# A four-layer graph network on one Trainium2 core: the first layer's ReLU made in two halves, with a wait for each

## The chip, the cores and the metric

The kernel runs on 1 core of one Trainium2 chip. The metric is the device time of one execution in microseconds (us); lower is better. Below, PE is TensorE, PEld its weight loads, ACT ScalarE, DVE VectorE, POOL GpSimd and SP SyncE.

## What is computed

Four graph layers run over 12500 nodes with 32 features and 400000 edges sorted by destination. Each layer is added to `x` after a layer norm and a ReLU. The change touches only the first, whose core in the reference is

```python
fwd_in = jnp.concatenate([x_future, x_past, edge_attr], axis=1)
flow_fwd = _mlp(fwd_in, W1f, b1f, W2f, b2f)          # relu(relu(h @ W1 + b1) @ W2 + b2)
fwd_agg = jax.ops.segment_sum(flow_fwd, future, num_segments=x.shape[0])
bwd_in = jnp.concatenate([x_past, x_future, edge_attr], axis=1)
flow_bwd = _mlp(bwd_in, W1b, b1b, W2b, b2b)
bwd_agg = jax.ops.segment_sum(flow_bwd, past, num_segments=x.shape[0])
```

So every edge passes through two small networks: 80 inputs (32 + 32 + 16), 64 hidden values and 32 outputs each.

## The kernel before

In the first stage the edges are cut into **spans** (49; `SPANS`). Inside a span they are sorted by the block of 128 nodes their source lies in, so that a span has 98 **cells** of 128 edges, one for each block. Four cells are a **unit** (`UNIT`), so a span has 25 units, 0 to 24, the last with two cells (`cells_in`). The stage thus has 1225 units, and nearly all of its work is the code for one unit, written once for each engine in a function `period` and kept in step by semaphores. The spans after the first are written out four at a time in a loop, and the last four behind it.

For unit `u` each engine does the following, in this order.

- **PE** (`period`): `first_layer(u)` multiplies the stacked first-layer weights by the 512 columns of `tall` into `p_hidden` (L1092; 128 rows, since both networks' 64 hidden values are stacked). `gather(u + 1)` transposes the next unit's records into `p_tall` (L1085). Where the unit has a **chunk** to place (640 edges of a coming span, in about every second unit) come `count` (L1041, L1034) and `take_near` (L1057). `second_layer(u)` puts the bias into `p_flow` (L1098) and then multiplies each cell's 128 columns of `hidden` by `w2` (L1101, one instruction a cell in the program, two passes each in the trace). `look_up(u + 2)` writes source rows into `p_tall` (L1073); it waits for ACT's copy of `tall` out of the same bank. `add_up(u - 1)` sums the finished flows of the unit before (L1119, L1123, L1124).
- **ACT** (`period`): `activate(u)` makes `hidden` from `p_hidden` with ReLU and a bias per partition (L905), `copy_tall(u + 1)` empties `p_tall` (L911), `copy_taken` is there in units with a chunk (L924), then `copy_flow(u)` (L943, L944), `copy_src(u + 2)` (L917) and `copy_counts(u - 1)` (L952, twice).
- **DVE** (`period`): `add_bwd(u - 2)` (L831, L832, L835) waits for PE's `add_up(u - 2)`; then `split(u - 1)` (L815, L818, L821), whose last piece `add_up(u - 1)` waits for, `hot_rows` (L781), `from_hots` and `to_hots` (L790, L800), and the placing of chunks (L745 to L751, L729, L737).

`reach(engine, semaphore, value)` is the wait used everywhere. The two in question are, on ACT and PE:

```python
nc.scalar.activation(hidden[q][:, 0:width], p_hidden[:, 0:width], ACT.Relu, bias=b1[:, 0:1]).then_inc(a_hidden, 1)
reach(pe, a_hidden, j + 1)      # in second_layer, between the bias and the first cell
reach(pe, a_tall, j)            # in look_up, j being that of unit u + 2
```

The stages behind (a small network on the nodes, and the three other layers) use none of this.

Of the kernel before, what the change touches and what calls it, by code (L numbers as in the profile page):

```python
# [11 lines left out]
ACT = mybir.ActivationFunctionType  # L12
AX = mybir.AxisListType.X

P = 128
# [38 lines left out]
def build(nc, a, out, n_nodes, n_edges):  # L54
# [48 lines left out]
    with ctx:  # L103
        def sb(name, shape, dt=F32, c=ctx):
            return c.enter_context(nc.sbuf_tensor(name, shape, dt))

        def ps(name, shape, c):
            return c.enter_context(nc.psum_tensor(name, shape, F32))
# [11 lines left out]
        def reach(eng, s, value):  # L120
            if not isinstance(value, int) or value > 0:
                eng.wait_ge(s, value)
# [141 lines left out]
        with ExitStack() as c:  # L264
# [4 lines left out]
            middle = sb("middle", [P, NC], c=c)  # L269
# [4 lines left out]
            b1 = sb("b1", [P, 1], c=c)  # L274
# [146 lines left out]
            hidden = [sb(f"hidden{q}", [P, WIDE], c=c) for q in range(2)]  # L421
# [11 lines left out]
            p_hidden = ps("p_hidden", [P, BANK], c)  # L433
# [27 lines left out]
            def cells_in(u):  # L461
                return min(UNIT, NB - u * UNIT)

            class Span:

                def __init__(self, j, i=None):
# [97 lines left out]
            with nc.Block() as block:  # L564
# [335 lines left out]
                def _(act):  # L900
                    def activate(z, u):
                        q = (z.k + u) % 2
                        reach(act, s_hidden, z.s * UNITS + (u + 1))
                        width = cells_in(u) * P
                        nc.scalar.activation(hidden[q][:, 0:width], p_hidden[:, 0:width], ACT.Relu, bias=b1[:, 0:1]).then_inc(a_hidden, 1)  # L905

                    def copy_tall(z, u):
                        q = (z.k + u) % 2
# [67 lines left out]
                    def period(z):  # L976
                        after = z.next()
                        for u in range(UNITS):
                            activate(z, u)
                            if u + 1 < UNITS:  # L980
                                copy_tall(z, u + 1)
                            elif not z.last:
                                copy_tall(after, 0)
                            for which, m in z.chunks_at(u):
                                if m < which.chunks:
                                    copy_taken(which, m)
                                else:
                                    copy_held(which)
                            reach(act, s_flow, z.s * UNITS + (u + 1))
                            for which, m in z.chunks_at(u):  # L990
                                if m < which.chunks:
                                    copy_near(which, m)
                            if not z.last and u == z.turn_at:
                                copy_turned(after)
                            if u == 1 and not z.first:
                                copy_node(z.before())
                            copy_flow(z, u)
                            if u + 2 < UNITS:
                                copy_src(z, u + 2)
                            elif not z.last:  # L1000
                                copy_src(after, u + 2 - UNITS)
                            if u >= 1 or not z.first:
                                copy_counts(*ago(z, u - 1))
                            if u == 0 and not z.first:
                                copy_wide(z.before())
                            if after.next().there and u == 2:
                                fill(after.next())
# [19 lines left out]
                def _(pe):  # L1027
# [66 lines left out]
                    def second_layer(z, u):  # L1094
                        q = (z.k + u) % 2
                        j = z.s * UNITS + u
                        reach(pe, a_flow, j)
                        nc.tensor.matmul(p_flow[:, 0:cells_in(u) * 2 * D], ones[0:PARTS, :], b2[:, 0:cells_in(u), :].rearrange("o t f -> o (t f)"), start=True, stop=False)  # L1098
                        reach(pe, a_hidden, j + 1)
                        for i in range(cells_in(u)):  # L1100
                            last = nc.tensor.matmul(p_flow[:, i * 2 * D:(i + 1) * 2 * D], hidden[q][:, i * P:(i + 1) * P], w2[:, :],  # L1101
                                                    start=False, stop=i == cells_in(u) - 1)
                        last.then_inc(s_flow, 1)
# [34 lines left out]
                    def period(z):  # L1138
                        after = z.next()
                        for u in range(UNITS):  # L1140
                            first_layer(z, u)
                            if u + 1 < UNITS:
                                gather(z, u + 1)
                            elif not z.last:
                                gather(after, 0)
                            for chunk in z.chunks_at(u):
                                count(*chunk)
                            reach(pe, a_flow, z.s * UNITS + u)
                            pe.sem_inc(d_turn, 1)
                            for which, m in z.chunks_at(u):  # L1150
                                if m < which.chunks:
                                    reach(pe, a_near, which.n(m))
                                    take_near(which, m)
                            if not z.last and u == z.turn_at:
                                turn(after)
                            if u == 1 and not z.first:
                                node(z.before())
                            second_layer(z, u)
                            if u + 2 < UNITS:
                                look_up(z, u + 2)  # L1160
                            elif not z.last:
                                look_up(after, u + 2 - UNITS)
                            if u >= 1 or not z.first:
                                add_up(*ago(z, u - 1))
# [164 lines left out]
        with ExitStack() as c:  # L1329
            w_stack = sb("g_w1", [TALL, P], c=c)  # L1330
            w2, b1, b2 = sb("g_w2", [P, 2 * D], c=c), sb("g_b1", [P, 1], c=c), sb("g_b2", [1, CHUNK, 2 * D], c=c)
# [13 lines left out]
            hidden = sb("g_hidden", [P, 2, BANK], c=c)  # L1345
# [3 lines left out]
            p_hidden = c.enter_context(nc.psum_tensor("g_p_hidden", [P, 2, BANK], F32))  # L1349
# [812 lines left out]
```

## Time and profile before

| | |
|---|---|
| median of 3 runs | 9564.93 us (9561.23 to 9577.19) |
| the profiled execution's own time | 9568.45 us |
| its span | 9566.6 us |
| busy share of the span: PE, PEld, DVE, ACT, POOL | 87%, 73%, 71%, 47%, 34% |
| mean granted TensorE clock | 0.946 |
| the stage of the change | 217 to 5615 us |
| first layer's activation, L905 | 1225 times, 831.4 us |
| second layer's cells, L1101 | 9604 weight loads, 1176.0 us |

A row of the timeline gives the start in us from the span's start, the duration in us, engine, line, operation, what is written and read, and how many instructions were merged into the row; in brackets stands how long the engine was idle ahead of it and what released it. A weight load's row (PEld) shows when its matmul could begin. "Lines" are those of the kernel before; those of the changed kernel are 4 to 5 higher.

### The profile page before, as it was taken

The numbers are of one execution on the slowest core, as the hardware profiler recorded it, in microseconds if no ns is written. First come the engines' busy times: TensorE is split into PE (matmuls) and PEld (weight loads), VectorE is DVE, ScalarE is ACT, GpSimd is POOL, SyncE is SP. The second block draws the span as 40 slices with busy tenths as digits, with TensorE's granted clock in tenths as the row PEclk, the third lists the DMA queues.
The fourth block names the chain that finished last, engine by engine and source line by source line (L and its number), as shares of the span: only waits on it lengthen the run. The fifth ranks groups of instructions, "written<-read, shape, count | busy, mean of one in ns | idle before, by whom it ended". The sixth has DMA issues, their size and how long they took to land. (4 is left out here: it accounts for less than half of the span.)

```text
span 9566.6 us, 291402 instructions
## 1 busy us (share of the span) xinstructions
PE 8299.2 (87%) x92591; PEld 6971.1 (73%) x92591; DVE 6779.3 (71%) x16661; ACT 4474.9 (47%) x10911; POOL 3252.5 (34%) x3133
## 2 busy tenths in 40 slices
PE   1999999999999999999999955777775896998797
PEld 0777777777777777777777733666665896996797
DVE  5898989999998989999899845999998001001100
ACT  0677777777777777777777731222222000000000
POOL 0666666666666666666566500000000000000000
PEclk9999999999999999999999976999998998997898
DMA  5676666676666666666667522333332886883686
GB/s 142 176 191 179 189 180 181 180 187 183 187 182 177 190 178 184 188 182 184 180 183 193 154 53 64 113 113 113 113 113 84 263 294 204 281 294 132 214 295 232
DMA packets 1216586, 1704.01 MB, mean 178 GB/s; under 512 B 397357, under 2 KB 931869, under 8 KB 1212702
## 3 DMA queue, kind: packets, MB, share of 16 engines
q1 hardware_dynamic: 959896, 1472.75, 52.0%
q10 hardware_dynamic: 155458, 135.01, 5.4%
q0 software_dynamic: 100000, 81.80, 2.9%
q8 instruction: 532, 8.72, 0.4%
q14 instruction: 700, 5.73, 0.2%
HBM read 1272.19 MB, written 416.81 MB: 177 GB/s over the span
## 5 line engine op out<-in xcount | busy, mean ns | idle before, releaser
L704 POOL DMA_INDIRECT records<-raw,to_row x3125 | 3251.5, 1040 | 2169.3 <-DVE to_row L751 1286.2
L1101 PE MATMUL p_flow<-w,hidden 128*128 128x64 f32 x9604 | 1344.8, 283 | 73.4 <-ACT hidden L905 17.4
L952 ACT ACTIVATE counted<-p_count 128x512 fp8e4<-128x512 f32 x2401 | 1365.7, 616 | 20.4 <-PE p_count L1119 10.6
L1101 PEld LDWEIGHTS p_flow<-w,hidden 128*128 128x128 f32 x9604 | 1176.0, 193 | 254.4 <-ACT hidden L905 165.8
L1124 PE MATMUL p_fwd<-parts 128*96 128x272 bf16 x4802 | 1336.5, 279 | 0.0
L1119 PE MATMUL p_count<-parts,from_hot 128*128 128x256 bf16 x4802 | 1311.6, 273 | 6.5 <-DVE parts L821 4.4
L1092 PE MATMUL p_hidden<-tall,w_stack 80*128 80x512 f32 (+1 forms) x2450 | 1253.1, 592 | 39.2 <-issue 39.2
L1085 PEld LDWEIGHTS p_tall<-identity,rec 128*80 128x80 f32 x4802 | 554.2, 119 | 671.6 <-issue 664.3
L1123 PE MATMUL p_bwd<-parts,from_hot 128*128 128x113 bf16 x4802 | 1030.7, 215 | 0.0
L905 ACT ACTIVATE hidden<-p_hidden,b 128x512 f32<-128x512 f32 x1225 | 831.4, 679 | 373.3 <-PE p_hidden L1092 356.0
L831 DVE TENSOR_TENSOR total<-p_bwd,total 128x388 f32<-128x388 f32 x1225 | 677.4, 553 | 309.1 <-PE p_fwd L1124 228.6
L800 DVE TENSOR_TENSOR parts<-offset_b,info 128x1088 bf16<-128x1088 bf16 x1225 | 868.0, 709 | 0.0
L1868 PE MATMUL l_p_got<-l_hp,l_src_hot 128*128 128x32 bf16 x14406 | 418.7, 177 | 460.0 <-DVE l_src_hot L1756 459.7
L1868 PEld LDWEIGHTS l_p_got<-l_hp,l_src_hot 128*128 128x128 bf16 x14406 | 386.1, 96 | 545.0 <-DVE l_src_hot L1756 371.5
L1085 PE MATMUL p_tall<-identity,rec 128*80 128x128 f32 x4802 | 735.7, 274 | 0.5 <-issue 0.5
L1762 DVE TENSOR_TENSOR l_to_hot<-offset_b,l_info 128x3808 bf16<-128x3808 bf16 x343 | 728.1, 2123 | 0.0
L911 ACT ACTIVATE tall<-p_tall 80x512 f32<-80x512 f32 x1225 | 702.7, 574 | 4.9 <-PE p_tall L1085 4.9
L1880 PE MATMUL l_p_sum<-l_to_hot,l_parts 128*96 128x272 bf16 x4802 | 673.1, 296 | 16.7 <-ACT l_wide L1844 12.6
L2035 PE MATMUL l3a_p_wide<-l3a_piece,l3a_parts 128*97 128x272 fp8e4 x4802 | 569.5, 280 | 96.2 <-DVE l3a_parts L195 96.2
L1124 PEld LDWEIGHTS p_fwd<-parts 128*96 128x96 bf16 x4802 | 598.1, 125 | 59.2
L2035 PE MATMUL l_p_wide<-l_piece,l_parts 128*97 128x272 fp8e4 x4802 | 568.3, 280 | 83.3 <-DVE l_parts L195 83.3
L943 ACT ACTIVATE parts<-p_flow 128x256 bf16<-128x256 f32 x1225 | 461.3, 377 | 366.0 <-PE p_flow L1101 363.8
(224 smaller groups left out, 14887.5 us busy)
## 6 DMA issues: line engine op xcount, KB each, us to landing
dst_row<-in_dst SPq DMA_DIRECT2D x625, 320.0 KB
l_piece<-counts SPq DMA_DIRECT2D x343, 476.0 KB
l3a_piece<-counts SPq DMA_DIRECT2D x343, 476.0 KB, 4.4
l3b_piece<-counts SPq DMA_DIRECT2D x343, 476.0 KB, 4.4
counts<-counted SPq DMA_DIRECT2D x1176, 136.0 KB
l_src_row<-src_rows SPq DMA_DIRECT2D x343, 448.0 KB, 3.9
src_row<-src_rows SPq DMA_DIRECT2D x1176, 128.0 KB
rec<-records SPq DMA_DIRECT2D x49, 2550.0 KB, 10.9
```

Source lines behind the costliest of these rows:

```text
L704: nc.gpsimd.indirect_dma_start(out=records[z.k], out_offset=bass.IndirectOffsetOnAxis(ap=to_row[z.k][:, m, t:t + 1], axis=0), in_=raw[r][: ...
L800: nc.vector.tensor_tensor(parts[q][:, 0:cells_in(u), 0:WINDOW].rearrange("p b (n w) -> p b n w", w=2), offset_b[:, :].rearrange("p (n w) - ...
L905: nc.scalar.activation(hidden[q][:, 0:width], p_hidden[:, 0:width], ACT.Relu, bias=b1[:, 0:1]).then_inc(a_hidden, 1)
L952: nc.scalar.activation(counted[r][:, 2 * n:2 * n + 2, 0:MAIN], p_count[n][:, :].rearrange("p (b w) -> p b w", b=2), ACT.Copy, saturate=Tru ...
L1085: last = nc.tensor.transpose(p_tall[0:FEED, i * P:(i + 1) * P], rec[z.k][:, i, u * REC:u * REC + FEED], identity[:, :])
L1092: nc.tensor.matmul(p_hidden[:, 0:width], w_stack[:, :], tall[q][:, 0:width], start=True, stop=True).then_inc(s_hidden, 1)
L1101: last = nc.tensor.matmul(p_flow[:, i * 2 * D:(i + 1) * 2 * D], hidden[q][:, i * P:(i + 1) * P], w2[:, :], start=False, stop=i == cells_in ...
L1119: counting = nc.tensor.matmul(p_count[i // 2][:, (i % 2) * MAIN:(i % 2 + 1) * MAIN], from_hot[q][:, i, :], parts[q][:, i, 0:MAIN], start=T ...
L1123: nc.tensor.matmul(p_bwd[:, i * TAILED:(i + 1) * TAILED], from_hot[q][:, i, :], parts[q][:, i, tailed], start=True, stop=True)
L1124: last = nc.tensor.matmul(p_fwd[0:ALL, 0:WINDOW], parts[q][:, i, forward], parts[q][:, i, 0:WINDOW], start=u == 0 and i == 0, stop=u == UN ...
L1868: last = nc.tensor.matmul(p_got[q][:, i * D:(i + 1) * D], src_hot[q][:, i * P:(i + 1) * P], hp[:, u * TURN + i, m * D:(m + 1) * D], start= ...
L2035: last = nc.tensor.matmul(p_wide[k][0:SPLIT, 0:WINDOW], parts[:, q * PIECE + b, :], piece[q][:, b, :], start=q == 0 and b == 0, stop=q == ...
```

## The change

`activate` makes two activations of half a unit each in place of one of the whole unit, and each raises `a_hidden`. In `second_layer` the first half of the cells (two of four, or one of two in unit 24) waits for the first of them, the second half for the second. Nothing else is changed.

```diff
+            def halves(u):
+                middle = cells_in(u) // 2 * P
+                return slice(0, middle), slice(middle, cells_in(u) * P)
+
...
                     def activate(z, u):
                         q = (z.k + u) % 2
                         reach(act, s_hidden, z.s * UNITS + (u + 1))
-                        width = cells_in(u) * P
-                        nc.scalar.activation(hidden[q][:, 0:width], p_hidden[:, 0:width], ACT.Relu, bias=b1[:, 0:1]).then_inc(a_hidden, 1)
+                        for at in halves(u):
+                            nc.scalar.activation(hidden[q][:, at], p_hidden[:, at], ACT.Relu, bias=b1[:, 0:1]).then_inc(a_hidden, 1)
...
                         nc.tensor.matmul(p_flow[:, 0:cells_in(u) * 2 * D], ones[0:PARTS, :], b2[:, 0:cells_in(u), :].rearrange("o t f -> o (t f)"), start=True, stop=False)
-                        reach(pe, a_hidden, j + 1)
                         for i in range(cells_in(u)):
+                            if i % (cells_in(u) // 2) == 0:
+                                reach(pe, a_hidden, j * 2 + (i // (cells_in(u) // 2) + 1))
                             last = nc.tensor.matmul(p_flow[:, i * 2 * D:(i + 1) * 2 * D], hidden[q][:, i * P:(i + 1) * P], w2[:, :],
                                                     start=False, stop=i == cells_in(u) - 1)
```

On PE, a unit without a chunk stood so before, from the transposes to `add_up` (a row is an instruction of the program, with the semaphores it waits for):

```order
L1085 MATMUL p_tall<-identity,rec 80x128
L1098 MATMUL p_flow<-b,ones 128x256 [waits act_flow]
L1101 MATMUL p_flow<-w,hidden 128x64 [waits act_hidden]
L1101 MATMUL p_flow<-w,hidden 128x64 x3
L1073 MATMUL p_tall<-hp,src_hot 128x32 [waits act_tall,dve_hot]
L1073 MATMUL p_tall<-hp,src_hot 128x32 x11
```

and stands so now:

```order
L1089 MATMUL p_tall<-identity,rec 80x128
L1102 MATMUL p_flow<-b,ones 128x256 [waits act_flow]
L1106 MATMUL p_flow<-w,hidden 128x64 [waits act_hidden]
L1106 MATMUL p_flow<-w,hidden 128x64
L1106 MATMUL p_flow<-w,hidden 128x64 [waits act_hidden]
L1106 MATMUL p_flow<-w,hidden 128x64
L1077 MATMUL p_tall<-hp,src_hot 128x32 [waits act_tall,dve_hot]
L1077 MATMUL p_tall<-hp,src_hot 128x32 x11
```

No matmul has moved; the third cell has a wait of its own. On ACT, a unit with a chunk stood so before:

```order
L952 ACTIVATE counted<-p_count 128x2x256 [waits pe_counted]
L905 ACTIVATE hidden<-p_hidden,b 128x512 [waits pe_hidden]
L911 ACTIVATE tall<-p_tall 80x512 [waits pe_tall]
L924 ACTIVATE taken<-p_rank,room 128x98 [waits pe_behind,dve_rank]
L934 ACTIVATE raw<-p_flow 128x5x32 [waits d_raw1,pe_flow]
```

and stands so now:

```order
L956 ACTIVATE counted<-p_count 128x2x256 [waits pe_counted]
L909 ACTIVATE hidden<-p_hidden,b 128x256 [waits pe_hidden]
L909 ACTIVATE hidden<-p_hidden,b 128x256
L915 ACTIVATE tall<-p_tall 80x512 [waits pe_tall]
L928 ACTIVATE taken<-p_rank,room 128x98 [waits pe_behind,dve_rank]
L938 ACTIVATE raw<-p_flow 128x5x32 [waits d_raw1,pe_flow]
```

Both halves stand ahead of the copy of `tall`, and the second waits for nothing but the first.

## Rows read from the trace of the kernel before

**Rows 1.** The page: busy time of each engine with its share and instructions.

```profile
PE 8299.2 (87%) x92591; PEld 6971.1 (73%) x92591; DVE 6779.3 (71%) x16661; ACT 4474.9 (47%) x10911; POOL 3252.5 (34%) x3133
```

**Rows 2.** Windows, the stage of the change.

```profile
core 0: us, PE busy (x) PEld busy (x) DVE busy (x) ACT busy (x) POOL busy (x), PEclk, DMA share, GB/s
217.00:5615.00 5398.00, 5246.62 (x56677) 4125.90 (x56677) 4904.58 (x14385) 3968.52 (x9966) 3246.53 (x3120) 0.99 0.66 179
```

**Rows 3.** Waits of weight loads, whole span: us in total, times, longest.

```profile
PEld p_flow L1101 <- ACT hidden L905: 165.8, 494, 0.5
```

**Rows 4.** Waits of matmuls, whole span.

```profile
PE p_flow L1101 <- ACT hidden L905: 17.4, 50, 0.4
```

**Rows 5.** Timeline, weight loads, unit 5 and the head of unit 6.

```profile
3121.22 0.30 PEld L1092 LDWEIGHTS p_hidden<-tall,w_stack 80*128 80x128 f32 x2
...
3122.72 0.09 PEld L1098 LDWEIGHTS p_flow<-b,ones 3*128 3x128 bf16 x1 [0.19 <-issue]
3123.13 0.97 PEld L1101 LDWEIGHTS p_flow<-w,hidden 128*128 128x128 f32 x8 [0.32 <-ACT hidden L905]
3123.96 0.46 PEld L1073 LDWEIGHTS p_tall<-hp,src_hot 128*128 128x128 bf16 x12
...
3125.37 0.30 PEld L1092 LDWEIGHTS p_hidden<-tall,w_stack 80*128 80x128 f32 x2
...
3127.43 0.09 PEld L1098 LDWEIGHTS p_flow<-b,ones 3*128 3x128 bf16 x1
3127.65 0.97 PEld L1101 LDWEIGHTS p_flow<-w,hidden 128*128 128x128 f32 x8
```

**Rows 6.** Timeline, ScalarE, unit 5.

```profile
3122.39 0.69 ACT L905 ACTIVATE hidden<-p_hidden,b 128x512 f32<-128x512 f32 x1 [0.26 <-PE p_hidden L1092]
3122.98 0.58 ACT L911 ACTIVATE tall<-p_tall 80x512 f32<-80x512 f32 x1
3124.27 0.39 ACT L943 ACTIVATE parts<-p_flow 128x256 bf16<-128x256 f32 x1 [0.72 <-PE p_flow L1101]
3124.55 0.38 ACT L944 ACTIVATE flow<-p_flow 128x256 f32<-128x256 f32 x1
```

**Rows 7.** Groups by shape: busy us, mean ns of one, idle before.

```profile
L905 ACT ACTIVATE hidden<-p_hidden,b 128x256 f32<-128x256 f32 x49 | 23.2, 473 | 1.0 <-PE p_hidden L1092 1.0
```

**Rows 8.** Timeline, all engines, one late unit of two cells.

```profile
5495.07 0.60 PE L1085 MATMUL p_tall<-identity,rec 128*80 128x128 f32 x4
...
5495.27 0.47 ACT L905 ACTIVATE hidden<-p_hidden,b 128x256 f32<-128x256 f32 x1
...
5495.71 0.59 ACT L911 ACTIVATE tall<-p_tall 80x512 f32<-80x512 f32 x1
...
5496.42 0.25 PEld L1073 LDWEIGHTS p_tall<-hp,src_hot 128*128 128x128 bf16 x7
```

**Rows 9.** Timeline, matmuls of the second and third cell in add_up.

```profile
3124.65 0.27 PE L1119 MATMUL p_count<-parts,from_hot 128*128 128x256 bf16 x1
...
3124.93 0.27 PE L1119 MATMUL p_count<-parts,from_hot 128*128 128x256 bf16 x1
```

**Rows 10.** Timeline, VectorE, head of unit 6 and split of unit 19.

```profile
3125.77 0.56 DVE L831 TENSOR_TENSOR total<-p_bwd,total 128x388 f32<-128x388 f32 x1 [0.24 <-PE p_fwd L1124]
...
3183.95 0.42 DVE L821 TENSOR_TENSOR parts<-left,parts 128x256 bf16<-128x256 f32 x1
```

**Rows 11.** Timeline, first weight load of add_up in unit 19.

```profile
3184.78 0.10 PEld L1119 LDWEIGHTS p_count<-parts,from_hot 128*128 128x128 bf16 x1
```

**Rows 12.** Timeline, all engines, unit 23 of a span.

```profile
3199.99 0.69 ACT L905 ACTIVATE hidden<-p_hidden,b 128x512 f32<-128x512 f32 x1
...
3200.11 0.09 PEld L1098 LDWEIGHTS p_flow<-b,ones 3*128 3x128 bf16 x1 [0.19 <-issue]
...
3200.58 0.37 ACT L911 ACTIVATE tall<-p_tall 80x256 f32<-80x256 f32 x1
...
3200.73 0.97 PEld L1101 LDWEIGHTS p_flow<-w,hidden 128*128 128x128 f32 x8 [0.54 <-ACT hidden L905]
```

## The prediction, made before the changed kernel was run

> **What bounds the kernel now.** I read the page first: PE is busy 87% of the span, DVE 71%, ACT 47% [rows 1]. A share over the whole span mixes stages, so the windows come next. The stage of the change lasts 5398 us; in it PE is busy 5247 us (97%), DVE 4905 (91%) and ACT 3969 (74%), at a granted clock of 0.99, which is the level of 2.4 GHz nearly throughout [rows 2]. So this stage is PE's, with DVE close behind. The rest of the span has nothing of the change in it.
>
> The waits then say where PE stands idle: its weight loads waited 494 times for the first layer's activation, 165.8 us together [rows 3]; in 50 of these places the matmul row shows a wait too, and those are the long ones [rows 4]. The timeline of two neighbouring units shows which units these are. In a unit without a chunk PE goes from the transposes straight to the bias (L1098, 3122.72) and has to wait until 3123.13 for the first cell (L1101); the activation ran from 3122.39 to 3123.08 [rows 5, 6]. In the next unit, with a chunk, PE has other work between, and the first cell follows the bias by 3127.65 - 3127.43 = 0.22 us, with no wait. So 0.22 is what the bias itself takes, and of the 0.41 us in the first unit only 0.19 is a real wait. From L1092 to the next L1092 the unit without a chunk takes 3125.37 - 3121.22 = 4.15 us [rows 5].
>
> **What the change removes.** The first cell waits for half an activation. The stage has 49 activations of 256 columns already (unit 24), of 473 ns, against 0.69 us for 512 [rows 6, 7]. The first half would end at 3122.39 + 0.47 = 3122.86, and with the 0.05 us that pass now from ACT's end to PE's start (3123.08 to 3123.13) the first cell could start at 2.91. The bias lets it start at 3122.72 + 0.22 = 3122.94. So the bias decides, and the whole 0.19 us is gone at L1101.
>
> **Does the third cell wait?** Eight passes take 3123.96 - 3123.13 = 0.83 us, so two cells take 0.42, and the third would start at 3123.36. The second half starts on ACT some time after the first. No row shows two activations with a bias back to back, so this is the unknown price, and I bound it. Below: two of 256 columns without a bias start 4.55 - 4.27 = 0.28 us apart [rows 6]. Above: the 256-column activation with its bias is followed by the next one 0.44 us later, but there the copy waited for transposes that ended at 5495.67, 0.04 before it, so ACT may have been free earlier [rows 8]. Between the two: the 512-column one starts 0.59 us before its follower and lasts 0.69, so the follower starts 0.10 before its end; L943, of 0.39 us, and L944, 0.28 behind it, give 0.11 [rows 6]. Hence 0.47 - 0.10 = 0.37, which I take. The second half then ends at 3122.39 + 0.37 + 0.47 = 3123.23 and is seen at 3.28, 0.08 before the third cell wants it. No wait there. The second wait itself costs PE nothing, since `add_up` has such a wait ahead of its third cell, and L1119 of the third follows that of the second at 3124.93 - 3124.65 = 0.28 us, one of its own durations [rows 9].
>
> **What the change adds.** ACT needs 0.37 + 0.37 = 0.74 us where it needed 0.59, so `copy_tall` starts 0.15 us later, and behind it stands PE's `look_up`, which waits for it and which now wants to start 0.19 us earlier. It would want 3123.96 - 0.19 = 3123.77. The copy starts at 3122.39 + 0.74 = 3123.13 and ends, after 0.58, at 3.71; the one late place where PE waits for exactly this shows 5496.42 - (5495.71 + 0.59) = 0.12 us from the copy's end to the look-up [rows 8]. That gives 3123.83: look-up starts 0.13 us earlier than now, not 0.19. A third of the gain turns into a new wait. What follows the copy on ACT in this unit is L943, with 0.72 us of idle time before it, and that hides the 0.15.
>
> The Trainium skill puts a rule against this split. ScalarE: Activation LUTs, section "What ACT_TABLE_LOAD costs", has an activation with a bias operand cost about 280 ns beside 0.833 ns a column, with some 93 ns of overlap between neighbours. As an estimate from the page a half holds ACT for 0.40 us, look-up starts 0.07 us earlier in place of 0.13, and the time would be about 9526.
>
> **Is the gain kept to the unit's end?** `add_up` needs DVE's `split`. DVE was idle 0.24 us at the head of unit 6, behind the unit that gets shorter [rows 10]; 0.11 of it are left. The narrow place is behind unit 17, where the indices of the next span are made: in unit 19 DVE ends its split at 3183.95 + 0.42 = 3184.37 [rows 10], and PE's `add_up` begins at 3184.78 [rows 11]. Two gains of 0.13 leave 0.15 of this margin. So nothing is taken back.
>
> **Unit 23** is different, as its gather is of two cells: bias 3200.11, first cell 3200.73, activation from 3199.99 [rows 12]. First half seen at 3199.99 + 0.47 + 0.05 = 3200.51, 0.22 earlier; third cell at 3200.93, second half seen at 3200.88; the copy is only 0.37 long, so the look-up is free. Gain 0.22 us. I take the 50 long waits for these.
>
> **Sum.** 444 x 0.13 = 57.7 and 50 x 0.22 = 11.0, together 68.7 us. Units with a chunk and unit 24 gain and lose nothing, as their first cell did not wait. 9568.45 - 68.7 = 9499.8, so 9500 us. The profiled execution lies 3.5 us above the median of the three runs (9564.93); less than 0.2% (19 us) can't be told from no change.
>
> **Rivals.**
>
> - *The whole wait comes back.* If the second half with the same bias follows at 0.28, the copy ends before 3123.6 and the look-up is free: 444 x 0.19 + 11 = 95, so 9473. For it: the lower bound. Against: the overlap of only 0.10 in both pairs of neighbours in [rows 6]. 16%.
> - *ACT's chain is longer, or DVE takes part of the gain.* At the upper bound, 0.44, the copy ends at 3122.39 + 0.88 + 0.58 = 3123.85, the look-up starts at 3123.97, as now, and only unit 23 gains, 10 us: 9558. Halfway, at 0.405, it is 0.06 a unit, with unit 23 38 us: 9531. DVE at 91% holding back half of the forecast's gain would give 9534. 14%, of which a third is within 0.2% of now.
> - *The added wait costs PE in all units.* It has to be resolved between passes 0.10 us apart, and 0.05 in each of 1225 units would cost 61 us and cancel the gain: 9561. Against: [rows 9]. 5%.
> - *Slower.* If the two halves do not overlap at all, each holds ACT for 0.47: the copy ends at 3122.39 + 0.95 + 0.58 = 3123.92, the look-up starts at 3124.04, 0.08 later than now. 444 x 0.08 = 36, less 50 x 0.16 in unit 23: 28 us, 9596. It turns at 0.44 us from half to half. Against: both pairs of neighbours in [rows 6] overlap. 3%.
> - *Nothing happens*, since the wait at L1101 hides another one right behind it that I do not see (look-up, `add_up`): within 0.2%. 2%.
>
> The estimate from the Trainium skill's page falls into the second of these.
>
> **How the numbers follow.** The forecast, 9485 to 9515, has 60%; the rivals have 16, 14, 5, 3 and 2. Faster by over 0.2%: 60 + 16 + 9 = 85, 0.85. Within: 5 + 5 + 2, 0.12. Slower: 0.03. The range takes in the lower bound with 8 us for a median that falls low, 9465, and on the other side the second rival's middle and its DVE form, 9535.
>
> **What would show it.** In the changed profile: L1101's idle time gone from the ACT row, first cell 0.22 behind the bias in all units; the two activations 0.37 apart, of 473 ns each; a new wait of PE's look-up for L911 in nine units of a span; units without a chunk 4.02 us long, those with one unchanged. It would be wrong if the halves stood 0.28 or 0.44 apart, if the third cell waited, or if a chunk unit grew.

## The result, and the profile after

| | before | changed |
|---|---|---|
| median of 17 runs each, one chip | 9568.5 us (9561.2 to 9577.2) | 9550.6 us (9535.5 to 9574.3) |
| ratio | | 0.9981 (0.9974 to 0.9988) |
| span and clock of the profiled execution | 9566.6 us, 0.946 | 9561.7 us, 0.943 |

The change gains 18 us, not the 69 of the forecast, and the time lies outside its range. The profiled execution is one of the slower of the changed kernel (own time 9563.5 us). Its page, the busy line (to [rows 1]):

```profile
PE 8338.6 (87%) x92591; PEld 7012.7 (73%) x92591; DVE 6783.0 (71%) x16661; ACT 4679.5 (49%) x12136; POOL 3240.5 (34%) x3133
```

ACT works 205 us more: 1225 further activations with their fixed part. What the prediction said of the single unit is there. Timeline of a unit 5, weight loads (to [rows 5]), then ScalarE (to [rows 6]), then ScalarE's two groups by shape:

```profile
3118.22 0.31 PEld L1096 LDWEIGHTS p_hidden<-tall,w_stack 80*128 80x128 f32 x2
...
3119.72 0.09 PEld L1102 LDWEIGHTS p_flow<-b,ones 3*128 3x128 bf16 x1 [0.19 <-issue]
3119.93 0.97 PEld L1106 LDWEIGHTS p_flow<-w,hidden 128*128 128x128 f32 x8
3120.82 0.40 PEld L1077 LDWEIGHTS p_tall<-hp,src_hot 128*128 128x128 bf16 x12
3121.21 0.10 PEld L1124 LDWEIGHTS p_count<-parts,from_hot 128*128 128x128 bf16 x1
...
3122.22 0.30 PEld L1096 LDWEIGHTS p_hidden<-tall,w_stack 80*128 80x128 f32 x2
```

```profile
3119.39 0.84 ACT L909 ACTIVATE hidden<-p_hidden,b 128x256 f32<-128x256 f32 x2 [0.26 <-PE p_hidden L1096]
3120.12 0.59 ACT L915 ACTIVATE tall<-p_tall 80x512 f32<-80x512 f32 x1
```

```profile
L909 ACT ACTIVATE hidden<-p_hidden,b 128x256 f32<-128x256 f32 x2352 | 987.8, 471 | 396.4 <-PE p_hidden L1096 384.5 <-issue 9.9
L915 ACT ACTIVATE tall<-p_tall 80x512 f32<-80x512 f32 x1176 | 690.3, 587 | 1.4 <-PE p_tall L1089 1.2
```

The two halves take 0.84 us together, so they start 0.84 - 0.47 = 0.37 apart; the first cell follows the bias by 0.21; nothing waits ahead of the third; the look-up starts 2.60 behind the unit's start, where it was 2.74; and the unit takes 4.00 us in place of 4.15. Units with a chunk still take 4.51. The waits of PE's weight loads in the whole execution, us in total, times, longest:

```profile
PEld p_count L1124 <- issue: 28.5, 113, 0.9
...
PEld p_flow L1106 <- ACT hidden L909: 19.5, 61, 0.4
```

The old wait has gone from 165.8 us to 19.5 [rows 3]; most of what is left stands in unit 23, 0.32 us in each. The new row above it stands ahead of `add_up` and names no releaser; its counterpart before (L1119) was 5.1 us in 19 places. The timeline shows what most of it is. `add_up` needs the last piece of DVE's split (L825), and in 58 of the 113 places, in units 18, 19 and 23 and with 16.4 of the 28.5 us, it starts 0.21 to 0.24 us behind that piece's end, so PE waits for DVE there; before, 4 places with 1.6 us were so.

So where is the gain? I added up all 49 spans by the number of the unit, from the start of one L1096 to the next, in both profiles. The eight chunk-free units 3, 5, 7, 9, 11, 15, 17 and 21 give 42.6 us and unit 23 gives 3.2. Unit 19, the ninth of the forecast's units, gives nothing: it takes 2.4 us more. Unit 18 takes back 25.6: in the median of the spans it takes 5.03 us where it took 4.51. (Unit 1 has 12.4 us more. In other kernels that sum lies anywhere from -16 to +12; the median of the unit, though, is 4.69 us in every kernel whose cells wait for the halves one by one and that keeps all of PE's waits, and 4.57 or 4.58 without.) Span 12 shows how unit 18 becomes late. VectorE at the end of its unit 17, before and then changed:

```profile
1635.38 0.72 DVE L800 TENSOR_TENSOR parts<-offset_b,info 128x1088 bf16<-128x1088 bf16 x1
1636.02 0.36 DVE L764 TENSOR_TENSOR src_at<-rec,block_at 128x200 bf16<-128x200 int32 x1
```

```profile
1630.83 0.72 DVE L804 TENSOR_TENSOR parts<-offset_b,info 128x1088 bf16<-128x1088 bf16 x1
1632.53 0.37 DVE L768 TENSOR_TENSOR src_at<-rec,block_at 128x200 bf16<-128x200 int32 x1 [0.98 <-DMA rec<-records]
```

DVE now waits 0.98 us for the records of the next span, so its split is late in unit 18, and PE waits for that. The records are loaded by SP (2.55 MB, about 11 us) once the last scatter of the span has landed. The last scatter on GpSimd and SP's load, before:

```profile
1621.81 0.95 POOL L704 DMA_INDIRECT records<-raw,to_row  x1 [0.30 <-issue]
```

```profile
1624.29 0.65 SPq L594 DMA_DIRECT2D rec<-records  x1
```

and in the changed kernel:

```profile
1617.40 0.95 POOL L708 DMA_INDIRECT records<-raw,to_row  x1 [0.30 <-issue]
```

```profile
1621.72 0.65 SPq L598 DMA_DIRECT2D rec<-records  x1
```

GpSimd is done 4.4 us earlier in the changed profile, the load starts only 2.6 us earlier: 1.53 us passed from GpSimd's end to the load before, 3.37 now. In the median of the spans it is 1.74 and 2.50 us. The experiments look for what holds it up.

### The profile page after: what moved, and what is told of

The parts are those of the page before. It is cut to its first block and busy times, and to the rows that moved or that the text cites. A ratio compares the mean times of both kernels' runs of the same rounds, so it can differ in the third digit from the quotient of the medians.

```text
span 9561.7 us, 294827 instructions
## 1 busy us (share of the span) xinstructions
PE 8338.6 (87%) x92591; PEld 7012.7 (73%) x92591; DVE 6783.0 (71%) x16661; ACT 4679.5 (49%) x12136; POOL 3240.5 (34%) x3133
## 5 line engine op out<-in xcount | busy, mean ns | idle before, releaser
L1106 PEld LDWEIGHTS p_flow<-w,hidden 128*128 128x128 f32 x9604 | 1181.0, 193 | 159.1 <-ACT hidden L909 19.5
L1096 PE MATMUL p_hidden<-tall,w_stack 80*128 80x512 f32 (+1 forms) x2450 | 1255.6, 593 | 38.9 <-issue 38.9
L909 ACT ACTIVATE hidden<-p_hidden,b 128x256 f32<-128x256 f32 (+1 forms) x2450 | 1018.5, 467 | 396.8 <-PE p_hidden L1096 384.8
L2040 PEld LDWEIGHTS l3a_p_wide<-l3a_piece,l3a_parts 128*97 128x97 bf16 x4802 | 555.8, 125 | 96.9 <-issue 96.2
```

The costliest lines, as they stand in the source:

```text
L909: nc.scalar.activation(hidden[q][:, at], p_hidden[:, at], ACT.Relu, bias=b1[:, 0:1]).then_inc(a_hidden, 1)
L1096: nc.tensor.matmul(p_hidden[:, 0:width], w_stack[:, :], tall[q][:, 0:width], start=True, stop=True).then_inc(s_hidden, 1)
L2040: last = nc.tensor.matmul(p_wide[k][0:SPLIT, 0:WINDOW], parts[:, q * PIECE + b, :], piece[q][:, b, :], start=q == 0 and b == 0, stop=q == ...
```

## The experiments

Each group of runs shares a chip and its runs of the kernel before (e17 has another chip than the rest of its group), and ratios are within a group; groups 1, 2 and 4 share one chip. Sums by unit are formed as above, against the profile of the kernel before.

**Group 1: is it the split, and is it the records?** *e1*: the halves on ACT alone, PE waiting for both ahead of the first cell.

```diff
-                            if i % (cells_in(u) // 2) == 0:
-                                reach(pe, a_hidden, j * 2 + (i // (cells_in(u) // 2) + 1))
+                            if i == 0:
+                                reach(pe, a_hidden, j * 2 + 2)
```

> The activation is made in two halves, but the first cell waits for both. By my reading of the trace the second half is seen 0.15 us later than the whole one was, so the first cell of a unit without a chunk starts 0.15 us later than in the kernel before (2.06 us behind L1092, was 1.91). Theory 1 (a chain from the last chunk's scatter over the load of the records to VectorE's indices sets the span) says such units have slack to lose in part, 494 x 0.15 = 74 us at most, less what the slack of that chain gives back (about 0.5 us a span, 24 us): 9615 to 9645. Theory 2 (VectorE is full everywhere, and TensorE's steps hardly count) says within 20 us of before, 9550 to 9590.

9794.6 us, ratio 1.0209 (1.0194 to 1.0223). A chunk-free unit takes 4.30 us, 0.15 more than before, as expected (both halves end 0.15 us behind the one activation). The time missed both ranges, for two reasons. The stage of the change took 112 us more, where the first theory allowed 74 at most. And the stage that follows, in which nothing was changed, took 1568 us where it takes 1461 in every other run of this group; group 4 explains that.

*e2* and *e3*: the span's last chunk placed in unit 11, not 12, without and with the split. *e4*: the split in all units but 15 and 17.

```diff
-                        now = [(2 * (m - EARLY), after, m) for m in range(EARLY, SPAN)] + [(HALF - 1, after, SPAN)]
+                        now = [(2 * (m - EARLY) - (m == SPAN - 1), after, m) for m in range(EARLY, SPAN)] + [(HALF - 1, after, SPAN)]
```

> The kernel before, with the last chunk of the coming span placed in unit 11 in place of 12. Theory 1: the records' load is issued some 2 us earlier in the span, which is slack that this kernel does not need; two chunks in neighbouring units may cost VectorE's margin 0 to 0.4 us a span. 9565 to 9590. Theory 2: the same. This run is the base for the next one.

> The changed kernel with the last chunk placed in unit 11. Theory 1: the load of the records is landed when VectorE comes to the indices, the added wait at unit 18 is gone, and the change is worth what it gains per unit: 8 units x 0.14 + 0.2 in unit 23 = about 1.2 us a span, 50 to 65 us below e2_before_early. Theory 2: no more than the 18 us that the change gave, since VectorE's work is the same.

> The change in all units but 15 and 17, the two between the last chunk's placing and the indices. Theory 1: VectorE comes to the indices 0.29 us later behind the last chunk, as before the change, so the wait there shrinks by 0.29 and nothing is lost elsewhere: equal to the changed kernel or up to 10 us better, 9535 to 9555. Theory 2: the gains of two units are missing, 2/10 of the 18 us: 9550 to 9558.

e2: 9587.9 us, 1.0003 (0.9994 to 1.0011). e3: 9556.7 us, 0.9968 (0.9955 to 0.998), 31 us below e2; unit 18 is back at 4.51. That the late records cause unit 18 is shown; that they are the whole loss is not, since the expected 50 to 65 did not come: unit 23 took 4.33 us, longer than before (4.15). e4: 9584.0 us, 0.9991 (0.9982 to 1.0), above both ranges in us; against the changed kernel on the same chip (e5 below, 0.9995) it can't be told apart. With no gain in units 15 and 17, DVE arrives in unit 17 no earlier against its records. Unit 18 is then 4.57 us in the median, nearly as before, and yet took back 17 us over all spans. So "a chain of fixed length, overtaken by shorter units" was only a part: the chain itself had become longer (2.66 us from GpSimd to the load, 1.74 before).

**Group 2: the second late load.** In unit 23 DVE's `hot_rows` needs the first source rows of the next span, which SP loads after its wait for the counts of unit 20. DVE's waits for the two loads (us in total, times, longest), before and then changed:

```profile
DVE src_at L764 <- DMA rec<-records: 31.3, 8, 20.3
DVE src_hot L781 <- DMA src_row<-src_rows: 16.2, 18, 5.6
```

```profile
DVE src_at L768 <- DMA rec<-records: 55.5, 32, 20.4
DVE src_hot L785 <- DMA src_row<-src_rows: 20.9, 31, 5.6
```

The source rows were late in some spans already before the change. A late span of the changed kernel, VectorE and then the weight loads:

```profile
3976.41 0.57 DVE L785 TENSOR_SCALAR src_hot<-src_row,row_id 128x512 bf16<-128x512 bf16 x1 [0.35 <-DMA src_row<-src_rows]
...
3977.21 0.44 DVE L825 TENSOR_TENSOR parts<-left,parts 128x256 bf16<-128x256 f32 x1
```

```profile
3974.56 0.30 PEld L1096 LDWEIGHTS p_hidden<-tall,w_stack 80*128 80x128 f32 x2
3977.88 0.10 PEld L1124 LDWEIGHTS p_count<-parts,from_hot 128*128 128x128 bf16 x1 [0.33 <-issue]
...
3978.88 0.30 PEld L1096 LDWEIGHTS p_hidden<-tall,w_stack 80*128 80x128 f32 x2
```

The split ends at 3977.65 and `add_up` starts 0.23 us later. The edit of *e6* and *e7* asks for the source rows at the end of SP's unit 21, ahead of that wait; *e5* is the changed kernel again, *e7* adds e3's edit, *e8* is both edits without the split.

```diff
-                            elif not z.first and u >= UNITS - 3:
-                                if u == UNITS - 3:
-                                    rows_kept(after)
-                                    for n in range(ROW_BUFFERS - 3):
-                                        load_src(after, n)
+                            elif not z.first and u == UNITS - 4:
+                                rows_kept(after)
+                                for n in range(ROW_BUFFERS - 3):
+                                    load_src(after, n)
+                            elif not z.first and u >= UNITS - 3:
                                 load_src(after, u - (UNITS - ROW_BUFFERS))
```

> The changed kernel as it is, on this chip and beside the kernel before, as the base of the other three. Both theories: 15 to 20 us below the kernel before (ratio 0.998), with DVE's indices 0.8 us late in unit 17 and unit 18 at 5.03 us.

> The change, and SP loads the first two source rows of the next span before it waits for the counts of unit 20 (some 4 us earlier), so that DVE has them in unit 23. Theory 1 (each chain of fixed length cuts off what was won ahead of it; the records' chain ends in unit 17 and is left as it is here): unit 18 keeps its 5.0 us, units 23 and 1 have little to give, as the records' chain has already held everything back; within 8 us of the changed kernel. Theory 2 (the rows' chain is what takes the gain back in units 23 and 1, whatever unit 18 does): 12 to 20 us below the changed kernel.

> The change with both chains loosened: the last chunk a unit earlier and the source rows loaded before the counts. Theory 1 (the two chains hold back all that was lost): unit 23 at 3.93 to 4.0 us, unit 1 back to 4.57, 50 to 65 us below the same kernel without the split, which is the fourth of this call. Theory 2 (DVE alone bounds units 24 to 1, and no load has a part in it): unit 23 gains 0.2 us, unit 1 stays at 4.69, 35 to 45 us below the fourth.

> The kernel before with both chains loosened and no split, the control of the third. Both theories: within 5 us of the kernel before, since neither chain ends last there; should it be more than 10 us faster, the chains had a price before the change as well and the third kernel must be read against this one.

| | median us | ratio | unit 18, 23 (median us) |
|---|---|---|---|
| e5, changed again | 9587.1 | 0.9995 (0.9986 to 1.0005) | 4.90, 4.32 |
| e6, rows early | 9554.8 | 0.9957 (0.9943 to 0.9971) | 4.90, 3.93 |
| e7, both early, split | 9533.8 | 0.9943 (0.993 to 0.9957) | 4.51, 3.93 |
| e8, both early, no split | 9580.1 | 0.9989 (0.998 to 0.9998) | 4.51, 4.15 |

On this chip the change alone is worth nothing that can be told, where I had expected 15 to 20 us. The early rows alone bring 32 us with it, more than I gave either theory, and unit 23 falls from 4.32 to 3.93, 0.21 below before. With both loads early the split is worth 46 us (e7 against e8). That lies between the two expectations, below the 50 to 65 of the first theory and just above the second's 35 to 45, and unit 1 stayed at 4.69 us, which was the second's sign: the two late loads held back much of the gain, but not all of it. Without the split both edits together bring 10 us. The same place in e7, VectorE:

```profile
3952.07 0.35 DVE L785 TENSOR_SCALAR src_hot<-src_row,row_id 128x512 bf16<-128x512 bf16 x1
```

**Group 3: PE's own instructions.** Why did the landing take longer? The DMA view of the microsecond from GpSimd's end on in span 12, changed kernel (queue, kind: packets, MB, share of 16 engines):

```profile
q1 hardware_dynamic: 125, 0.12, 33.7%
q8 instruction: 1, 0.02, 9.6%
q0 software_dynamic: 32, 0.03, 8.5%
```

The middle row is one packet that takes 9.6% of 16 us of engine time, 1.54 us on one of the 16 engines, in just this place. It is a load of 16 KB of code. In the kernel before, the stretch around the same place, past SP's load (1621.5 to 1624.7), has no q8 row. Over 47 spans such a load began between 1.8 us before and 0.9 us after GpSimd's end in 9 before and in 27 now; in the changed kernel SP's load began 2.94 us behind GpSimd's end in these 27 on average, 1.96 in the other 20. The Trainium skill, Runtime: NRT & Kernel Launch, section "Instruction fetch mechanics", has code refilled in 16 KiB blocks of 256 instructions by a DMA queue of the engine's own, at a cost that is "mostly hidden". The packet size agrees (543 loads, 8.90 MB on this profile's page). "Mostly hidden" doesn't hold everywhere in this case: group 4 has a stage that such loads make over 100 us longer.

The change gives PE two instructions more in each unit, for the values of its waits (1448 recorded in the first span of four, 1398 before; 1422 in e10 and 1372 in e11 below). So the places of these loads move. Four runs on that: *e9*, the kernel before with a second, met wait ahead of the third cell; *e10*, the change without two waits of PE that others imply; *e11*, the same two left out of the kernel before; *e12*, e7 without `bias=b1[:, 0:1]`, so that the bias b1 is left out of the computation.

```diff
                         j = z.s * UNITS + u
-                        reach(pe, a_flow, j)
                         nc.tensor.matmul(p_flow[:, 0:cells_in(u) * 2 * D], ones
...
-                        reach(pe, v_total, j * 3)
```

> The kernel before with a second, already met wait for the activation ahead of the third cell: PE gets one or two more instructions a unit, as in the change, and nothing is split. Theory 3 (PE's code is loaded in pieces of 16 KB, about 1 us each on one DMA engine; longer code moves their places, and one that falls on the last scatter of a span delays the records): the landing behind GpSimd's end grows from a median of 1.74 us to 2.0 to 2.6, unit 18 gets longer in some spans, 3 to 15 us slower. Theory 1 (nothing but the units that became shorter moves anything): equal to the kernel before within 3 us, landing as before. A third reading, that the added wait itself costs PE time, would show as over 0.02 us in every unit, 25 us.

> The change with two waits of PE left out that others imply (that of the second layer for the flow's copy, taken just before, and that of the sums for the former totals, which lie ahead of the awaited split on VectorE), so that PE's code is about as long as before the change. Theory 3: the landing returns to 1.6 to 1.9 us, DVE has its records in unit 17, unit 18 is back to 4.5 to 4.6 us in most spans, the waits of add_up for PE's own queue (28.5 us in 113 places) go to under 10 us, and the time is 25 to 45 us below the changed kernel's. Theory 1: within 8 us of the changed kernel.

> The kernel before with the same two waits left out, the control of the run ahead of it. Both theories: within 5 us of the kernel before where the two waits cost nothing; theory 3 allows up to 15 us slower, if its loads fall on the scatters' end, which their places would show.

> The seventh run's kernel (both chains loosened) without the bias in the two halves, which leaves b1 out of the computation: halves 0.26 to 0.28 us apart. If the look-up is held by the tall copy as forecast, it starts 0.19 in place of 0.145 us earlier, units without a chunk take 3.95 to 3.96 us, and the time is 15 to 25 us below the seventh's. If PE's own queue or the sums' wait ends last there instead, they stay at 4.00 us and the time within 5 us of the seventh's.

| | median us | ratio | stage of the change | next stage | GpSimd's end to load |
|---|---|---|---|---|---|
| before | 9574.9 | 1 | 5380 | 1461 | 1.74 |
| e9 | 9570.6 | 0.9996 (0.9987 to 1.0005) | 5383 | 1461 | 1.69 |
| e10 | 9624.4 | 1.0053 (1.0039 to 1.0067) | 5319 | 1564 | 1.67 |
| e11 | 9693.6 | 1.0129 (1.0114 to 1.0145) | 5394 | 1571 | 2.39 |
| e12 | 9477.5 | 0.9905 (0.989 to 0.992) | 5284 | 1461 | 2.73 |

(Stages are from the profiles, us, that of the change from the start of its first unit to that of its last; "before" there is the profile of the first chip. e12 has the last chunk in unit 11, and the kernels so placed have 2.62 to 2.95 in the last column.) e9 added no recorded instruction in the end (1398), so it doesn't test moved code and tells only that a wait already met costs nothing measurable ahead of the third cell. e10 and e11 missed: they are slower where I expected faster and the same, and again by 103 and 110 us in the next stage. In the stage of the change e10 is 53 us shorter than the changed kernel (5372). A chunk-free unit of e10, weight loads:

```profile
3422.77 0.30 PEld L1096 LDWEIGHTS p_hidden<-tall,w_stack 80*128 80x128 f32 x2
...
3425.37 0.40 PEld L1077 LDWEIGHTS p_tall<-hp,src_hot 128*128 128x128 bf16 x12
3425.70 0.10 PEld L1122 LDWEIGHTS p_count<-parts,from_hot 128*128 128x128 bf16 x1
...
3426.72 0.19 PEld L1096 LDWEIGHTS p_hidden<-tall,w_stack 80*128 80x128 f32 x1
```

The look-up starts at 2.60 as in the changed kernel, so it still waits for the tall copy, and yet the unit takes 3.95 us and not 4.00: `add_up` starts 0.33 behind the look-up, in the changed kernel 0.39. In e12 the look-up is free (2.55), `add_up` follows 0.39 behind it, and the unit takes 3.95 as well. So the look-up's wait by itself cost nothing. My reading is that the waits of `add_up` behind it are worked off only once it is released, and that this makes `add_up` 0.05 us late. In e11, where no look-up waits, leaving the waits out brings nothing (4.15). (e12's stage is 50 us shorter than e7's, where I had expected 15 to 25; 37 of them are in the eight chunk-free units.)

The same two waits have a price where `add_up` waits for DVE. A late unit 23 of e10, VectorE and then the weight load:

```profile
4042.56 0.44 DVE L825 TENSOR_TENSOR parts<-left,parts 128x256 bf16<-128x256 f32 x1
```

```profile
4043.13 0.10 PEld L1122 LDWEIGHTS p_count<-parts,from_hot 128*128 128x128 bf16 x1 [0.22 <-issue]
```

From the split's end to `add_up` it is 0.13 us here. In unit 19 of the changed kernel the distance is 0.21 to 0.24 in 36 of 48 spans, in e10 0.11 to 0.14 in 41. One of the two left-out waits, that for `v_total`, stands in `add_up` behind the wait for the split, so I put the 0.1 us down to it, though an added wait cost nothing in e9; no run leaves it out alone.

**Group 4: the place of the code.** *e13* is e10 with 130 instructions of PE that do nothing at the end of the stage, *e14* is e11 with 80, *e15* the kernel before with 110, *e16* is e7 with the two waits left out and 130, *e17* has these at the start of PE's program.

```diff
                     node(final)
+                    for _ in range(130):
+                        pe.sem_inc(d_turn, 1)
```

> The tenth run's kernel (the change, less two waits of PE that others imply) with 130 further instructions of PE that do nothing, at the end of the stage. In the tenth run the stage of the change was 53 us shorter than in the changed kernel, while the next stage, in whose code nothing differs, took 1564 in place of 1461 us and had 213 in place of 16 loads of 16 KB of code. Theory 3, as it now reads (code of PE that straddles such a piece is loaded again in each turn of a loop, and the two waits had a price of their own once the activation no longer hid them): that stage is back to 1461 us and 16 loads, the stage of the change stays at 5315 to 5325 us, ratio to the kernel before 0.993 to 0.995. Rival (leaving the two waits out slows the next stage in another way, so its place has no part in it): 1564 us again, ratio 1.005.

> The kernel before less the same two waits, with 80 idle instructions of PE at the end of the stage: the control of the run ahead of it. Theory 3: next stage 1461 us in place of 1571, the stage of the change 5380 to 5397 us as in the eleventh run, so 0 to 17 us above the kernel before. That the two waits are worth 50 us only with the split would then be shown.

> The kernel before with 110 idle instructions of PE at the end of the stage and nothing else: by the count of PE's instructions ahead of the next stage this puts its loop where the slow runs had it. Theory 3: next stage 1560 to 1575 us with some 200 loads of 16 KB, 105 to 120 us slower in all, with no work changed. Rival: within 8 us of the kernel before.

> The split with everything that the runs showed to stand in its way taken away: last chunk a unit earlier, source rows loaded before the counts, the two implied waits of PE left out, and 130 idle instructions to keep the next stage's loop in its place. Nothing of the computation is left out. Theory: units without a chunk 3.95 us, unit 23 3.84 to 3.93, unit 18 4.51, stage of the change 5275 to 5300 us, 80 to 105 us below the kernel before (ratio 0.989 to 0.992). Rival (the two gains are the same one, found twice): within 10 us of the better of the seventh and the thirteenth, ratio 0.993 to 0.995.

> The sixteenth run's kernel with its 130 idle instructions moved to the start of PE's program, where PE waits some 200 us for the first chunks. In the sixteenth run they stood at the end of the stage and the pause behind it grew from 94 to 109 us. If that is their price, the pause is back to 94 us and the time 10 to 18 us below the sixteenth's, ratio 0.991 to 0.992. The pieces of PE's code fall on other places of the loop then, so the stage of the change can move by 10 us either way, from what the fourteenth run showed; if it moves by more, the place of the code weighs as much as the split.

| | median us | ratio | stage of the change | next stage, its loads of 16 KB |
|---|---|---|---|---|
| e13 | 9574.6 | 0.9985 (0.9974 to 0.9995) | 5347 | 1461, 16 |
| e14 | 9615.9 | 1.0027 (1.0017 to 1.0038) | 5406 | 1461, 16 |
| e15 | 9702.7 | 1.012 (1.0105 to 1.0134) | 5389 | 1566, 213 |
| e16 | 9522.3 | 0.993 (0.9917 to 0.9943) | 5310 | 1461, 16 |
| e17, another chip | 9495.6 (before 9564.0) | 0.9929 (0.9916 to 0.9943) | 5292 | 1461, 16 |

The next stage is settled. The same windows of it, before, e10, e15 and e13 (stretch, length, busy us of each engine, clock, DMA share, GB/s):

```profile
5900.00:7361.00 1461.00, 1060.31 (x19551) 963.09 (x19551) 1460.06 (x1757) 407.56 (x731) 0.00 (x0) 0.95 0.34 111
```

```profile
5841.00:7404.00 1563.00, 1089.15 (x19532) 989.51 (x19529) 1463.11 (x1755) 407.38 (x731) 0.00 (x0) 0.91 0.34 106
```

```profile
5922.00:7488.00 1566.00, 1092.37 (x19522) 990.82 (x19523) 1463.58 (x1755) 407.06 (x730) 0.00 (x0) 0.90 0.35 106
```

```profile
5885.00:7346.00 1461.00, 1059.30 (x19541) 961.74 (x19542) 1460.06 (x1756) 407.37 (x731) 0.00 (x0) 0.95 0.36 111
```

DVE is busy throughout in the first and the last and idle for 100 us in the two others, with the same work. And the loads of code in these stretches, first in e10, then in e13:

```profile
q8 instruction: 213, 3.49, 1.1%
```

```profile
q8 instruction: 16, 0.26, 0.1%
```

It is a loop whose code is loaded again in its turns in some places of PE's code (e1, e10, e11, e15) and isn't in others. e15 shows this with no work changed: idle instructions alone cost 105 us there, as expected. The same section of the Trainium skill has a taken branch outside the present window force such a load before execution goes on; 213 loads against 16 fit that, and no run here tests the branch by itself. The same stage of e1 has 213 loads as well.

The stage of the change is not settled to the same degree. e13, on another chip, took 28 us more in it than e10 with the same code there, outside its range (5315 to 5325), and so missed its ratio of 0.993 to 0.995 too; e16 and e17 differ by 18 with the same work; and e14 missed too, as it took back 23 us in unit 18 with no split at all, at 2.49 us from GpSimd to the load. The kernels with the last chunk in unit 12 sort as follows:

| | spans with a load of code at GpSimd's end | GpSimd's end to load, median us | unit 18 took back, us |
|---|---|---|---|
| no split: before, e9, e15 | 3 to 9 | 1.69 to 1.92 | -1 to 3 |
| split: e10, e13 | 9 to 12 | 1.67 to 1.79 | 9 |
| no split: e11, e14 | 28 to 32 | 2.39 to 2.49 | 11 to 23 |
| split: changed, e5, e6 | 20 to 29 | 2.33 to 2.56 | 26 to 29 |

(e4, split but for two units, has 22 spans, 2.65 and 17.) So the landing becomes longer with the loads of code, with or without the split, and this takes back at least as much as the shorter units do by themselves. Two things stand against loads of code as the whole cause. e1 has 2.10 with 4 such spans. And with the last chunk in unit 11 the time is 2.78 to 2.95 whether 3 spans (e3, e7) or 28 and 31 (e8, e2) have such a load, so something else lengthens the landing there; what it is stays open.

e16 missed its 80 to 105 us: it is 64 below the kernel before, nearer to the rival by which the two gains are partly the same one. The pads have a price: the pause behind the stage is 109 us in e13 and e16, 95 in e17, 94 before. e17 missed as well (0.9929, not 0.991 to 0.992). It has that pause back, but its stage of the change begins at 233 us and e16's at 221, so about 12 us are paid in front instead. Against its own runs of before it is 68 us faster, 4 more than e16; of the 23 us between the two profiles 22 lie between the chips' runs of before.

## Why the prediction was wrong, point by point

- **What bounds the kernel** (PE, the 0.19 us at L1101): right. That wait is gone in units without a chunk, and the first cell follows the bias by 0.21.
- **Halves 0.37 apart, no wait at the third cell, the wait itself free**: right to 0.01 us (0.372), and e9 and [rows 9] agree on the last.
- **Look-up 0.13 earlier**: measured 0.14, and the unit is shorter by as much. The reason was incomplete. Not the look-up's wait alone but `add_up`'s own waits behind it set the 0.05 us that are missing to the whole 0.20 (e10, e12). The estimate of 0.40 us for a half, from the Trainium skill, ScalarE: Activation LUTs, section "What ACT_TABLE_LOAD costs", was too long against the 0.37 measured; the row of 256 columns gave the better value.
- **"So nothing is taken back"**: this is the step that failed. I compared DVE's split with PE in units 6 and 19 and took DVE's own inputs as early enough. They weren't. DVE's records in unit 17 had about 0.6 us to spare in the median span, and its source rows were late in 18 places already before; both come by SP and DMA, whose chains did not get shorter with the units. The late records took back 25.6 us in unit 18 of the profile, and of unit 23's 11 us 3 were left. The remedies show it: on one chip the split is worth 3 us alone, 31 with the records early (e3 against e2) and 46 with both loads early (e7 against e8). The remaining 23 of the 69 are not traced one by one.
- **The margin of 0.15 us in unit 19**, in the same step: the 0.41 us between the split's end and `add_up` are not all margin, since `add_up` starts 0.22 behind the split even when it waits for it. So 0.19 were there, and two gains of 0.14 use up more. By that estimate unit 19 should take 4.10 us; it takes 4.09 in e3 and e7, and 4.27 in the changed kernel, where the records are late as well. The forecast counted the full gain of this unit, 6 us.
- **What the change adds**: I costed ACT's instructions and PE's wait, not the two instructions that compute the wait's value. They move PE's code: loads of code begin beside the last scatter in 27 spans in place of 9. That this is a cause of the longer landing rests on the table in group 4, on e11 and e14 above all, in which moved code with no split did the same; no run moved that one load alone, and it isn't the only cause. The eight units gave 42.6 us where 0.144 x 392 = 56 were due, as some of them take 4.06 to 4.18 us and not 4.00; why stays open.
- **Unit 23, 0.22 us**: right in e6 and e7 (0.21), not in the changed kernel.
- **The sum**: 444 x 0.13 + 50 x 0.22 holds for the places where nothing else came last. With the loads early and the waits left out, the stage of the change is 69 us (e16) and 88 (e17) shorter than before, by units of 3.95 us in place of 4.00.
- **Rivals**: "DVE takes part of the gain" was on the right track, with 9534 for half of it; I let it hold back through its load of 91%, and it was in the main two transfers that it waits for, and a margin read too wide. Of the 69 us 51 were missing.

The versions that beat both kernels by most are e16 and e17, 0.7% below the kernel before, with nothing of the computation left out; the change alone gives 0.2% on one chip and nothing on another.

## What to carry to other kernels

When a unit of work gets shorter, go through every input of the engine that comes second, DMA loads and the queue that issues them above all, and ask how long each is there before it is wanted: the gains of the units ahead add up, and where their sum passes the least of these margins the rest is lost. Take from a margin the time that passes from the release to the start. Count added register and wait instructions as code, not only as time, and compare the instruction loads of both profiles. If an untouched stage changes its length, look at its loads of code before anything else.

## What the runs showed of the hardware

- The same loop took 1461 or 1564 to 1571 us by its place in PE's code alone, with 16 or 213 loads of 16 KB; 110 idle instructions ahead of it decided it.
- A load of 16 KB of code holds one DMA engine for about 1 us (median 0.99), 1.54 in the place shown. In the changed kernel's spans with such a load at GpSimd's end SP's load of the records began 2.94 us behind it, in the others 1.96; with the last chunk in unit 11 no such difference was seen.
- `add_up` starts 0.22 us behind the DVE instruction it waits for, and 0.12 with one wait less behind that one (e10).
- Two ReLUs with bias of 128x256 start 0.37 us apart at 471 ns each, without the bias (e12) 0.28 us at 381 ns.
- 130 idle semaphore instructions made a pause 15 us longer, 0.12 us each.
